# A gated cross-attention and ternary feed-forward kernel: value bias moved between VectorE and TensorE, order of the first row changed

## The diff under test

Of the eight value blocks with n of 2 or 3 in a row, VectorE biases two in place of six, and TensorE the others; so TensorE adds the value bias in 14 of 16. In the setup, the first tiles of row 1's x are loaded ahead of the value weights and not behind the stores of the bias parts; the copies of the transposed value weights go to ScalarE and VectorE in turn, and not all to ScalarE; three of four sums of `out_w` stand behind them, two of those behind the first SiLU of row 0; ScalarE takes three of the copies of `out_w`. In every row the copy of the codes of tile 1 (`xq_T` in tile 0's turn) stands ahead of a part of the queries, and the statistics of x for tile 2 (and 0) stand behind the attention delta.

The diff:

```diff
@@ -354,7 +354,7 @@
         g_done = per_row("gate_product", NT * NCH)
         v_done = per_row("val_product", NT * NCH)
         silu_done = per_row("silu_done", NT * NCH)
-        vb_ready = per_row("val_biased", 2 * (NT - 1))
+        vb_ready = per_row("val_biased", 2)
         hid_ready = per_row("hidden_ready", NT * NCH)
         hm_ready = per_row("hidden_max", NT * 2)
         hg_ready = per_row("hidden_gamma", NT)
@@ -400,9 +400,13 @@
             c, h = g // 2, g % 2
             return (wg, wv)[n][:, 2 * h:2 * h + 2, c * CW:(c + 1) * CW]
 
+        def out_w_T(g):
+
+            return wo2[:, 8 * (g % 2):8 * (g % 2 + 1), (g // 2) * P:(g // 2 + 1) * P]
+
         def by_scalar(n, g):
 
-            return n < 2 and (n, g % 2) in COPIED_BY_SCALAR
+            return (n, g % 2) in COPIED_BY_SCALAR and (n < 2 or g >= OUT_W_EARLY)
 
         def copied(n, g):
 
@@ -438,7 +442,7 @@
         BIAS_ROWS += [(2 * g, 1 + 2 * g, g, slice(2 * CW, 4 * CW)) for g in range(2)]
 
         def biased_by_vector(t, n):
-            return t != 2 and n >= 2
+            return t in (0, 3) and n == 2
 
         def biased(t, n):
 
@@ -610,6 +614,9 @@
             sp.dma_start(bo_left[:, :], bo.rearrange("(p c) -> p c", p=P)).then_inc(s_bias, 16)
             for c in range(W_CHUNKS):
                 load_w(0, c)
+            for t in range(2):
+                sp.wait_ge(s_h0_tr, t + 1)
+                sp.dma_start(xa[:, t, :], x[1, t * P:(t + 1) * P, :]).then_inc(xa_loaded[t].sem, 16)
             load_w(1, 0)
             load_w(1, 1)
             sp.wait_ge(s_pe, TURN["ctx", KC - 1] + 1)
@@ -619,9 +626,6 @@
             for r in range(PARTS):
                 sp.dma_start(bias_dram[r].rearrange("j g (p c) -> p (j g) c", p=P),
                              bias_cut.rearrange("p j g c -> p (j g) c")).then_inc(s_bst, 16)
-            for t in range(2):
-                sp.wait_ge(s_h0_tr, t + 1)
-                sp.dma_start(xa[:, t, :], x[1, t * P:(t + 1) * P, :]).then_inc(xa_loaded[t].sem, 16)
             sp.wait_ge(s_bst, 16 * PARTS)
             for r, at, g, cols in BIAS_ROWS:
                 sp.dma_start(bias_parts[GROUP * r:GROUP * r + PARTS * PARTS, at * CW:at * CW + cols.stop - cols.start],
@@ -829,8 +833,11 @@
             def weight_copy(n, g):
 
                 act.wait_ge(s_wtr, W_GROUPS * n + g + 1)
-                A.activation(weight_T(n, g), half(gate_val_w_bank(n, g)).rearrange("p (k n) -> p k n", k=2), ACT.Identity,
-                             bias=round_c[:, 1:2]).then_inc(s_wcopy, 1)
+                if n == 2:
+                    dst, src = out_w_T(g), half(out_w_bank(g)).rearrange("p (k n) -> p k n", k=8)
+                else:
+                    dst, src = weight_T(n, g), half(gate_val_w_bank(n, g)).rearrange("p (k n) -> p k n", k=2)
+                A.activation(dst, src, ACT.Identity, bias=round_c[:, 1:2]).then_inc(s_wcopy, 1)
 
             def norm(row, t):
 
@@ -983,17 +990,13 @@
                     inverse_rows(0, 0)
                     weight_copy(0, 4)
                     weight_copy(0, 6)
-                    round_w(1, 1)
+                    round_w(1, 2)
                     sum_abs(2, 0)
                     act.wait_ge(s_vd, 16)
                     wait(act, v_loaded, 0, 16 * 2)
-                    for g in range(4):
+                    for g in range(0, W_GROUPS, 2):
                         weight_copy(1, g)
                     sum_abs(2, 1)
-                    for g in range(4, 8):
-                        weight_copy(1, g)
-                    for i in range(2, W_CHUNKS - 1):
-                        sum_abs(2, i)
 
                 if b is FIRST:
                     first_row()
@@ -1013,7 +1016,8 @@
                         if att and ffn and (t, n) == (2, 0):
                             result(*ahead(b, t, -2))
                         if ffn and not prev and (t, n) == (0, 0):
-                            sum_abs(2, W_CHUNKS - 1)
+                            sum_abs(2, 2)
+                            sum_abs(2, 3)
                         if pre and (t, n) == (3, 1):
                             h_high(c, 2)
                         if n == NCH - 1 and t > 1 and update:
@@ -1024,6 +1028,8 @@
                             round_w(2, n - 1)
                         if ffn and not prev and (t, n) == (1, 0):
                             round_w(2, W_CHUNKS - 1)
+                        if ffn and not prev and t == 1 and n < 3:
+                            weight_copy(2, 2 + 2 * n)
                         if att and t == 2 and n:
                             c_high(n - 1)
                         if down and t < NT - 1 and n in (CODES_AT, CODES_AT + 1):
@@ -1183,7 +1189,7 @@
                     wait(dve, k_loaded, 0, 16 * 2 * HPC)
                 src = half(out_w_bank(g) if n == 2 else gate_val_w_bank(n, g))
                 if n == 2:
-                    dst = wo2[:, 8 * (g % 2):8 * (g % 2 + 1), (g // 2) * P:(g // 2 + 1) * P]
+                    dst = out_w_T(g)
                     src = src.rearrange("p (k n) -> p k n", k=8)
                 else:
                     dst = weight_T(n, g)
@@ -1283,8 +1289,8 @@
                     if update:
                         wait(dve, wo_done, row, t + 1)
                         V.bn_stats(stats[:, t, 1, :], psA[0]).then_inc(ln_stat.sem, 1)
-                    pre_last = pre and update and tx == NT - 1
-                    pre = pre and tx < 2
+                    pre_last = pre and update and tx != 1
+                    pre = pre and not pre_last
                     if pre:
                         x_stats_start(c, tx)
                     if update:
@@ -1416,9 +1422,17 @@
                     weight_clip(1, 0)
                     weight_copy(0, 5)
                     weight_copy(0, 7)
-                    weight_clip(1, 1)
-                    for i in range(W_CHUNKS // 2, W_CHUNKS):
-                        weight_round(1, i)
+                    weight_round(1, 1)
+                    wait(dve, k_loaded, 0, 16 * 2 * HPC)
+                    dve.wait_ge(s_kd, 16)
+                    dve.wait_ge(s_vd, 16)
+                    wait(dve, v_loaded, 0, 16 * 2)
+                    weight_copy(1, 1)
+                    weight_clip(1, 2)
+                    weight_copy(1, 3)
+                    weight_round(1, 3)
+                    weight_copy(1, 5)
+                    weight_copy(1, 7)
                     statistics(True, False, 0, 1, 0)
 
                 if b is FIRST:
@@ -1435,7 +1449,6 @@
                         statistics(update, pre, *nxt, t)
                     for n in range(NCH):
                         if out_w_now and t == 1 and n == 2:
-                            weight_copy(2, 6)
                             weight_copy(2, 7)
                         if att and t == 2 and n in (0,1,2,):
                             attention_out(n)
@@ -1449,12 +1462,13 @@
                             weight_scale(2)
                         if out_w_now and t == 0 and n > 1:
                             if n == 3:
+                                xq_T(*nxt)
                                 weight_copy(2, 0)
                             weight_clip(2, n - 2)
                         if out_w_now and t == 1:
                             if n < 2:
                                 weight_clip(2, 2 + n)
-                            for g in ((2, 3), (4, 5), (), ())[n]:
+                            for g in ((3,), (5,), (), ())[n]:
                                 weight_copy(2, g)
                         if n == 0:
                             if update:
@@ -1480,6 +1494,8 @@
                                 hidden_max(t, 1)
                             if update and att and t == 2:
                                 xq_T(*nxt)
+                        if att and t == 0 and n == NCH - 1 and update and not out_w_now:
+                            xq_T(*nxt)
                         if att and t == 0 and n:
                             q_low(a, n - 1)
                     if ffn:
@@ -1487,9 +1503,7 @@
                     if att and t == 1:
                         for i in range(NPAIR // 4):
                             bound(i)
-                        if pre:
-                            x_stats(c, t + 1)
-                    if update and att and t < 2:
+                    if update and att and t == 1:
                         xq_T(*nxt)
                     if out_w_now and t == 0:
                         weight_copy(2, 1)
@@ -1718,7 +1732,10 @@
                     if t == 0 and not prev:
                         for h in range(2):
                             pe.wait_ge(*copied(0, 2 * i + h))
-                        pe.wait_ge(*copied(1, max(2 * i + 1, i + 2)))
+                        for h in range(2):
+                            pe.wait_ge(*copied(1, 2 * i + h))
+                        if i < 2:
+                            pe.wait_ge(*copied(1, i + 2))
                     if i == 0 and t:
```

(8 more changed lines are left out.)

## The program it belongs to

```python
def bit_linear(x, w, b):
    gamma_x = clip(max(abs(x), axis=-1), 1e-05, None)
    scale_x = 127.0 / gamma_x
    x_dq = clip(round(x * scale_x), -128, 127) / scale_x
    gamma_w = clip(mean(abs(w)), 1e-05, None)
    w_dq = clip(round(w / gamma_w), -1, 1) * gamma_w
    return einsum('bsd,hd->bsh', x_dq, w_dq) + b

x = x + tanh(g_xattn) * layernorm(rs * (softmax(q @ k.T / sqrt(32)) @ v @ Wo.T + bo)) * ln_gamma + ln_beta
    # q from layernorm(x), k and v from ctx_2048; tanh(g_xattn) multiplies gamma and beta
h = layernorm(x)
gate = silu(bit_linear(h, gate_w, gate_b))      # 512 -> 2048
val = bit_linear(h, val_w, val_b)               # 512 -> 2048
x = x + tanh(g_ffn) * bit_linear(gate * val, out_w, out_b)   # 2048 -> 512
```

## Where the time went without the edit

| what | before |
|---|---|
| time, median of 3 runs | 760.57 us (756.33 to 760.81) |
| the profiled execution: time, span | 759.37 us, 757.6 us |
| PE busy in the span | 688.0 us (91%) |
| DVE busy | 624.4 us (82%) |
| ACT busy | 528.6 us (70%) |
| POOL busy | 316.8 us (42%) |
| PE busy from 0 to 200 us | 163.5 us, granted clock 0.80 to 1.00 |
| PE busy from 200 to 680 us | 466.7 us, granted clock 1.00 |

### One profiled run, no edit

One profiled execution on the slowest core, in us unless ns is written; L12 is line 12 of the kernel. 1 busy time (PEld: TensorE's weight loads), 2 busy tenths in 40 slices (PEclk: granted clock), 3 DMA queues, 4 the chain that ended last, 5 costly groups with the idle time before them and its releaser, 6 DMA issues.

```text
span 757.6 us, 13548 instructions
## 1 busy us (share of the span) xinstructions
PE 688.0 (91%) x4221; PEld 336.1 (44%) x4269; DVE 624.4 (82%) x1274; ACT 528.6 (70%) x701; POOL 316.8 (42%) x482
## 2 busy tenths in 40 slices
PE   4989665969999989998999899989998999999996
PEld 4434344434544444444444444444444544454442
DVE  6859788599878988798889888988798879878875
ACT  4466879877668865887678766786678656965563
POOL 4301314222563447344643464446444553353530
PEclk9989895989999999999999999999999999999999
DMA  9873344412654354534553364326433642253212
GB/s 326 250 252 100 105 124 140 118 28 42 114 125 90 84 113 97 117 83 100 108 118 83 62 145 93 79 70 152 90 73 80 137 91 58 57 115 79 71 43 70
DMA packets 179026, 81.14 MB, mean 107 GB/s; under 512 B 158199, under 2 KB 158491, under 8 KB 178350
## 3 DMA queue, kind: packets, MB, share of 16 engines
q1 hardware_dynamic: 178990, 80.69, 44.2%
HBM read 38.77 MB, written 10.56 MB: 65 GB/s over the span
## 4 chain that ended last, share of the span: by engine, by line
PE 45%; DVE 29%; issue 12%; ACT 6%; DMA 4%; SPq 2%; POOL 1%; DVEq 1%; ACTq 0%; another core or an unknown queue 0%
PE psum L1738 15%; PE psum L1772 10%; PE psum L1763 8%; PE psum L1827 5%; DVE psum L1246 3%; DVE hmax L1259 3%; DVE arena L1226 2%; ACT arena L908 2%; PE psum L1969 2%; DVE arena L1349 2%; DVE arena L1225 2%; DMA arena<-in_L_xattn_Wq 2%; DVE arena L1251 1%; DVE xmax L1331 1%; DVE stats L1319 1%
## 5 line engine op out<-in xcount | busy, mean ns | idle before, releaser
L1738 PE MATMUL psum<-ternary,xqT 128*128 128x512 f16 x1024 | 246.8, 382 | 2.3 <-ACT arena L868 1.5
L1738 PEld LDWEIGHTS psum<-ternary,xqT 128*128 128x128 f16 x1024 | 96.2, 98 | 119.5 <-issue 9.7
L678 POOL TENSOR_TENSOR rstd<-var_e,minus_half 128x1 f32<-128x1 f32 x64 | 39.8, 622 | 199.9 <-DVE var_e L1297 102.0
L1763 PE MATMUL psum<-ternary,arena 128*128 128x512 f16 x496 | 119.4, 379 | 1.8 <-DMA arena<-arena 1.8
L868 ACT ACTIVATE arena<-psum,dequant 128x512 f32<-128x512 f32 x128 | 86.0, 678 | 28.0 <-PE psum L1742 24.5
L1254 DVE SCALAR_TENSOR_TENSOR arena<-psum,dequant,arena 128x512 f32<-128x512 f32 x80 | 59.5, 745 | 28.1 <-ACT arena L868 27.2
L876 ACT ACTIVATE arena<-arena,round_c,hscale 128x1024 f32<-128x1024 f32 x62 | 73.6, 1236 | 13.0 <-DVE hscale L1271 12.9
L1772 PE MATMUL psum<-wo_hi,arena 128*128 128x512 f16 x256 | 82.6, 384 | 0.0
L1259 DVE TENSOR_REDUCE hmax<-arena 128x1 f32<-128x1024 f32 x64 | 77.6, 1212 | 0.5
L1772 PE MATMUL psum<-arena,wq_hi 128*128 128x512 f16 x256 | 76.1, 379 | 0.2
L908 ACT ACTIVATE arena<-arena,round_c 128x1024 f16<-128x1024 f32 x62 | 71.0, 1145 | 0.3
(11 more groups left out here) (215 smaller groups left out, 1299.5 us busy)
## 6 DMA issues: line engine op xcount, KB each, us to landing
arena<-in_x SPq DMA_DIRECT2D x64, 256.0 KB, 2.8
out<-arena SPq DMA_DIRECT2D x31, 256.0 KB, 2.3
arena<-in_L_ffn_gate_w SPq DMA_DIRECT2D x4, 1024.0 KB, 13.7
arena<-in_L_ffn_out_w SPq DMA_DIRECT2D x3, 1024.0 KB, 4.8
ternary<-in_L_ffn_val_w SPq DMA_DIRECT2D x2, 1024.0 KB, 11.8
kcur<-k_scratch SPq DMA_DIRECT2D x56, 32.0 KB, 2.2
arena<-arena SPq DMA_TRANSPOSE x90, 3.1
ternary<-in_ctx SPq DMA_DIRECT2D x1, 1024.0 KB, 5.4
```

The source lines that it names most:

```text
L1738: ins = M.matmul(ps[:], xqT[:, t % 2, k, :], w[:, k, cols], start=(i >= 2 and k == 0), stop=(k == KC - 1 and not last_bias))
L1763: ins = M.matmul(psO[:], hidT[t % 2][:, k, :], wo2[:, k, :], start=(k == 0), stop=(k == FC - 1))
```

## Timing with the edit

Faster: a run takes 1.6% less time than it did.

The changed kernel takes 748.09 us (median of 6 runs) where the kernel before takes 759.58 us beside it: a ratio of 0.984, 95% interval 0.981 to 0.988. A second set of runs gave 748.24 us and 0.985 (0.983 to 0.988). The forecast was 746 us, within 737 to 756.

A forecast was written before the change was run, and what follows sets the result against it. Two regimes: repeating rows with TensorE nearly full, and setup with row 0, where TensorE waits for transfers, VectorE and ScalarE. 760.6 - 5 (six rows) - 5 (x) - 5 (sums 4, VectorE 1) gave about 746 us, between 737 and 756.

The forecast's parts named there:

- four more TensorE products: Repeating rows: four more bias products per row, at 0.22 us each, add 0.9 us to TensorE.
- TensorE's waits that would vanish: Repeating rows: TensorE's waits for the attention delta and inverse scales, 1.8 us a row, both vanish.
- all three moves: Repeating rows: VectorE's biases, codes' copy and x statistics move out of the way of both waits; about -0.9 us a row.
- The price of one product: Repeating rows: one more bias product costs TensorE 0.22 us; the VectorE operation it replaces takes 0.76 us.
- sums of `out_w` out of the way: Start of row 0: value weights' copies no longer stand behind one of these sums, and two engines share them; -4 us.
- VectorE's shorter work in row 0: Row 0: VectorE has less work there, counted as -1 us.
- The earlier x: Setup: row 1's x, loaded ahead of the value weights, ends VectorE's 7.2 us wait; counted as -5 us.
- this limit: Start of row 0: the transfer of out_w still has to end before out_w is rounded, so -4 us was counted.
- two sums of `out_w`: Start of row 0: two sums on ScalarE, 2.00 us, stand in the chain of waits ahead of the first SiLU.
- The strongest way to the other side: Whole kernel: TensorE bounds, its waits only move, four products a row cost 7 us in eight rows; 767 us, no separate chance.
- the later value weights: Setup: value weights land later, so x counts -5 us; in the 767 us case they eat the setup's gain.

The follow-up runs named there:

- a second execution of the same setup: The changed kernel with VectorE adding the value bias in six blocks of a row again: 754.98 us, ratio 0.994 to the kernel before.

## Looking back

### Why the prediction was right, and where it was not

**What made the kernel faster.** Two independent gains, 11.8 us between the two profiles (spans of 757.6 and 745.8 us) together with 0.6 us at the end.
- About 4.6 us in six repeating rows, all of it by the move of the value bias: with that move alone the six rows took 463.7 us where they took 468.2 before, and with everything changed 463.6.
- About 6.6 us in the setup and row 0: the first attention-weighted sum in row 0's feed-forward part starts at 186.06 us and not at 192.62. By the same start in other runs, the earlier load of row 1's x gives 2.9 us of it, an earlier place of one TensorE product (`largest_to_all`, which spreads the largest key) 1.9 us, and the new order of the weights' copies and sums 0.5 us, which is less than two executions differ. The other 1.3 us the kernel with the value bias alone moved has as well; they arise between 91 and 103 us, ahead of all value blocks, and no part of the change is shown to give them.

**The rows: right in sum.** The prediction set four more TensorE products (0.9 us a row) against 1.8 us of TensorE's waits that would vanish, -0.9 us a row in six rows. From 200 to 680 us TensorE waited 5.7 us for VectorE's attention delta and 3.7 us for the inverse scales, each in five rows, and for neither after the change. These five rows fell from 78.3 to 77.3 us. In the sixth there was no wait to take away, and it rose from 76.60 to 77.25 us. So the price is 0.65 us a row, a little under the forecast, and the waits are worth 1.7 us in five rows and not in six.

The paradox that more work on the busiest engine shortens the time is real here. TensorE was busy 97% of a row and yet not the only limit: it waited for VectorE at points where VectorE ran through a long sequence without a pause. With the bias moved alone a row took 77.30 us; with all else changed and only the bias put back it took 78.56 us and the whole kernel 755.0 instead of 748.2 us.

**The rows: one step wrong.** The prediction had all three moves take the waits away: bias, codes' copy and x statistics. Only the bias counted. With the other two and the old bias, the wait for the inverse scales, behind the codes' copy, vanished, but the one for the delta grew from 1.1 to 2.0 us, about as much as both before: the reordering passed VectorE's backlog on to the next wait. Taking some 2.5 us of work from VectorE (67.62 to 65.17 us busy in a row with the bias moved alone; the prediction counted 3.0) removed it, and now VectorE waits 1.9 us for TensorE at the same point.

The price of one product was read rightly: 0.22 us in the chain of waits for 512 columns. The Trainium skill, "TensorE: Matmul & The Clock Gate", section "Wait — 56ns, not 53.3ns?", states 215.7 ns from start to start for such products at the full clock; the trace agrees.

**The setup: too large a sum, and a term that was not in it.** The prediction counted -10 us: 5 for x, 4 for the sums of `out_w` out of the way, 1 for VectorE's shorter work in row 0. The start of row 0's sum moved by 6.6 us, and the three named terms account for about 3.4 of them.
- The earlier x: VectorE's 7.2 us wait vanished as forecast. With the old order of the rest it is worth 2.9 us at that point (3.5 us of the whole time), not 5: VectorE, done with x 7 us earlier, then waited 4.1 us for `largest_to_all`, which stood behind a group of value products in TensorE's order.
- That product: the change also puts it ahead of the group, and VectorE's wait for it falls to 0.5 us. The prediction does not name this move. It is worth 1.9 us by the profiles of the changed kernel and of the one with the old order of copies, sums and this product: so much earlier row 0's attention starts its weighted sums, at 86.27 and not 88.16 us, ahead of all moved copies and sums. By a second execution of the same setup, at 84.71 us, it is 3.5 us.
- The order of copies and sums: row 0's first gate product starts 7.8 us earlier, at 125.4 instead of 133.2 us (129.6 us with copies and sums put back). But the sum of `out_w` needs its last chunk, whose transfer is issued only 5.5 us earlier, at 124.05 instead of 129.56 us, and the chunk lands later than ScalarE is ready. ScalarE and TensorE in the changed kernel:

```profile
133.59 1.91 ACT L824 ACTIVATE arena<-extra 128x2048 f16<-128x2048 f32 x1 [1.36 <-DMA extra<-in_L_ffn_out_w]
```

```profile
135.83 0.38 PE L1671 MATMUL psum<-wsum,ones 128*128 128x1 f32 x2 [3.39 <-DVE wsum L1160]
```

TensorE stands for 3.4 us where it stood for 1.1 us before, so of 7.8 us 5.6 are left when the total of `out_w` is taken. The prediction named this limit and still took 4 us for the sums; about 0.5 us of their own is left in row 0. It also read 2.00 us of ScalarE as two sums of `out_w`; they are one sum in two instructions (1.91 us, and 0.19 us to read the accumulator).
- VectorE's shorter work in row 0: not seen. With the bias alone moved, row 0's first gate product starts 1.2 us earlier than before and its first attention-weighted sum 1.3 us earlier, so that some 0.1 us arises between the two.

That the forecast came within 2 us of the measured 748 us is in part luck: the setup's named terms were 6.6 us too large, and `largest_to_all`, the 1.3 us that no part of the change is shown to give, and the lower time of the kernel before beside the changed one (759.6, not 760.6 us) made up for much of it.

**The strongest way to the other side** (TensorE is the bound, its waits only move, and the later value weights eat the gain: 767 us) did not come about. With the bias alone moved, 753.7 us, the waits did not move elsewhere. Only the sixth row shows the price without a gain. No run isolates the cost of the later value weights.

### What to carry to other kernels

An engine that is busy 97% of a repeating stretch can still be waiting for another. Read its remaining waits, and find which engine ran without a pause before each: work taken from that one may be worth more than its cost on the busy engine. Count only the rows that have the wait: in the one without it, the same move cost 0.65 us. Reordering the backlogged engine only moved its delay to the next wait; taking work away ended it. In a setup, look for the next thing that has to arrive, a transfer or a product in another engine's fixed order, before counting a removed wait in full.

### What was not expected of the hardware

A late transfer cost TensorE more than the wait. With row 1's x loaded late in the changed kernel, TensorE stood 8.11 us, and its next eight value products took 5.65 us where they take 3.70 us in the changed kernel. The granted clock was 0.50 of full speed (1.2 GHz, the lower of its two levels) from 55.1 to 59 us and 1.00 from 60 us on; in the changed kernel it was 1.00 from 40 to 60 us. So a product that started 5.95 us late became 8.0 us of the whole time.

The length of the wait alone does not tell when this happens. Eight such products took 5.67 us in the kernel before, behind a wait of 3.45 us, and 5.40 us behind one of 1.71 us with bias, codes' copy and x statistics moved. In the changed kernel they stand behind a wait of 0.6 us, and took 3.70 us in one profiled execution and 5.40 us in the other.

The Trainium skill, "TensorE: Matmul & The Clock Gate", section "What's actually happening", says that the array falls to 1.2 GHz when it idles and goes back to 2.4 GHz after sustained work. The trace with x loaded late agrees: the slow products stand right behind the wait, and the clock is back while TensorE is busy without a pause.
